# A graph layer with eight experts on one core: other node sets and chunks, later scatters, and a second staging buffer for results

### What is the reference?

```python
N, D, E, X, H = 3125, 256, 53125, 8, 1024
def gnn(x, src, dst, edge_w, weight, bias):
    support = x @ weight
    return segment_sum(support[src] * edge_w[:, None], dst, N) + bias   # dst is sorted
def ffn(x):                                   # one token per node
    logits = x @ Wg + bg
    top_w, top_i = top_k(logits, 2); top_w = softmax(top_w)
    w = sum(one_hot(top_i, X) * top_w[..., None], axis=1)
    out = 0
    for e in range(X):
        out += w[:, e:e+1] * (gelu(x @ W1[e] + b1[e]) @ W2[e] + b2[e])
    return out
x = x + gnn(layernorm(x), src, dst, edge_w, W, b)
x = x + ffn(layernorm(x))
```

### What does the change do?

The sets are cut as (4, 4, 2), (4, 3), (4, 4) blocks, seven chunks and not eight; the first sweep begins after 23 pairs of edges (21 before) and the tiles carry 29 pairs (31 before). Scatters stand later in GpSimd's order. Before the last scatter GpSimd now adds the first four of eight old tiles, the other four come after it, and seven (nine before) are left for the last sweep. The bias is added into `ost` as before, but the weighing writes a second buffer `osw`, from which stores and adds go; in the last sweep the bias step comes first and the weighing at the end of the next tile. The tables of the last sweep are made within tile 15, and the ranking stands one step earlier in its tile.

```diff
-CHUNK_BLOCKS = ((4, 3, 2), (4, 4), (4, 2, 2))
+CHUNK_BLOCKS = ((4, 4, 2), (4, 3), (4, 4))
...
-    PAIRS_AT = (3, 3, 3, 3, 3, 2, 2, 2, 2, 3, 2, 2, 1, 0, 0, 0)
+    PAIRS_AT = (3, 3, 4, 3, 2, 2, 2, 2, 2, 2, 1, 2, 1, 0, 0, 0)
...
-    LINEAR_AT = {v: CHUNKS[L0 + n] for n, v in enumerate((3, 5, 9, 11, 13))}
+    LINEAR_AT = {v: CHUNKS[L0 + n] for n, v in enumerate((3, 4, 8, 13))}
...
-    SEND_AT = [COMPLETE[c.index] + pairs_beside(c) + 1 for c in CHUNKS[:L0 - 1]] + [U0]
-    SEND_AT += [min(HEAD_U[v] + 2 + PAIRS_AT[v] // 2, NP) for v in RANK_AT]
+    SEND_AT = [COMPLETE[0] + pairs_beside(CHUNKS[0]) + 2] + [U0 - 1] * (L0 - 2) + [U0 + 1]
+    SEND_AT += [min(HEAD_U[v] + PAIRS_AT[v] // 2 + (3 if c in [s.last for s in SETS] else 4), NP) for v, c in RANK_AT.items()]
...
-    OLD = ([(7, 8), (6, 9), (5, 10)], [(0,), (1, 14), (2, 13), (3, 12), (4, 11)])
+    OLD = ([(7, 8), (6, 9), (5, 10), (4, 11)], [(0,), (1, 14), (2, 13), (3, 12)])
...
-        ost = sb("ost", [128, TH, D])
+        ost, osw = sb("ost", [128, TH, D]), sb("osw", [128, TH, D])
...
             def add_tile(r):
-                pool.wait_ge(q.ready, (r + 1) * (TH + 1))
+                pool.wait_ge(q.ready, (r + 2) * (TH + 1))
                 pool.sem_inc(s_go, 1)
                 for h in range(TH):
                     pool.indirect_dma_start(out, bass.IndirectOffsetOnAxis(add_i[:, h:h + 1], 0),
-                                            ost[:, h, :], None, compute_op=ALU.add).then_inc(q.added[h], 16)
+                                            osw[:, h, :], None, compute_op=ALU.add).then_inc(q.added[h], 16)
 
             for c, a, z in zip(CHUNKS, [0] + SEND_AT, SEND_AT):
                 gather_pairs(a, z)
+                if c is CHUNKS[-1]:
+                    for h in range(TH):
+                        pool.indirect_dma_start(out, bass.IndirectOffsetOnAxis(pad_i[:, h:h + 1], 0),
+                                                fill[:, h, 0:D], None).then_inc(q.added[h], 16)
+                    pool.wait_ge(s_pads, 16)
+                    for s in SETS[:STILL]:
+                        for d in s.chunks:
+                            pool.wait_ge(ch.stored[d.index], 32)
+                    for h in range(TH):
+                        pool.wait_ge(q.added[h], 16)
+                    for tiles in OLD[0][:2]:
+                        add_old(0, tiles)
                 send(c)
 
-            for h in range(TH):
-                pool.indirect_dma_start(out, bass.IndirectOffsetOnAxis(pad_i[:, h:h + 1], 0),
-                                        fill[:, h, 0:D], None).then_inc(q.added[h], 16)
...
-            for tiles in OLD[0]:
+            for tiles in OLD[0][2:]:
                 add_old(0, tiles)
...
-                    if v in RANK_AT and step == 2:
+                    if v in RANK_AT and step == 1:
                         rank(RANK_AT[v])
...
-            def bias_and_weigh(g, b2_row, weighed):
+            def with_bias(b2_row):
                 V.tensor_tensor(ost[:, :, :], ps_o[:, :].rearrange("p (h d) -> p h d", h=TH), b2_row.to_broadcast([128, TH, D]), ALU.add).then_inc(q.biased, 1)
+
+            def weigh_tile(g, weighed):
...
                 for h in range(TH):
-                    V.tensor_scalar(ost[:, h, :], ost[:, h, :], w_tab[:, bass.ds(g, 1), h], None,
+                    V.tensor_scalar(osw[:, h, :], ost[:, h, :], w_tab[:, bass.ds(g, 1), h], None,
                                     ALU.mult).then_inc(weighed, 1)
...
+            def results_in(r):
+                e = dve.value_load(expert_i[0:1, bass.ds(r, 1)], min_val=0, max_val=X - 1)
+                dve.wait_ge(q.result, r + NV)
+                dve.wait_ge(q.ready, (r + 1) * (TH + 1))
+                with_bias(b2_bc[:, bass.ds(e, 1), :])
 
             def results_to_add(r):
-                g = r + AHEAD
-                e = dve.value_load(expert_i[0:1, bass.ds(r, 1)], min_val=0, max_val=X - 1)
-                dve.wait_ge(q.result, g + 1)
                 for h in range(TH):
                     dve.wait_ge(q.added[h], (r + 1) * 16)
-                V.tensor_copy(add_i[:, :], node_tab[:, bass.ds(g, 1), :].rearrange("p a h -> p (a h)")).then_inc(q.ready, 1)
-                bias_and_weigh(g, b2_bc[:, bass.ds(e, 1), :], q.ready)
+                V.tensor_copy(add_i[:, :], node_tab[:, bass.ds(r + AHEAD, 1), :].rearrange("p a h -> p (a h)")).then_inc(q.ready, 1)
+                weigh_tile(r + AHEAD, q.ready)
...
                 with dve.Fori(first, end) as r:
                     g = r + AHEAD
                     hidden_low(g, 0)
-                    results_to_add(r - 1)
+                    results_in(r - 1)
                     for j in range(1, NQ):
                         hidden_low(g, j)
                     tile_low(g + 1)
+                    results_to_add(r - 1)
```

More of the change, by code:

```diff
@@ L159, in gnn_moe_layer @@
         assert HEAD_U[v] >= COMPLETE[c.index]
-    SEND_AT = [COMPLETE[c.index] + pairs_beside(c) + 1 for c in CHUNKS[:L0 - 1]] + [U0]
-    SEND_AT += [min(HEAD_U[v] + 2 + PAIRS_AT[v] // 2, NP) for v in RANK_AT]
+    SEND_AT = [COMPLETE[0] + pairs_beside(CHUNKS[0]) + 2] + [U0 - 1] * (L0 - 2) + [U0 + 1]
+    SEND_AT += [min(HEAD_U[v] + PAIRS_AT[v] // 2 + (3 if c in [s.last for s in SETS] else 4), NP) for v, c in RANK_AT.items()]
     assert sorted(SEND_AT) == SEND_AT and SEND_AT[-1] == NP
     FILL_AT = ([2 + e for e in range(X)], [11 + e for e in range(X)])
-    OLD = ([(7, 8), (6, 9), (5, 10)], [(0,), (1, 14), (2, 13), (3, 12), (4, 11)])
+    OLD = ([(7, 8), (6, 9), (5, 10), (4, 11)], [(0,), (1, 14), (2, 13), (3, 12)])
     OLD_AT = {1 + n: tiles for n, tiles in enumerate(OLD[1])}
-    OLD_SPANS = [[(5, 8), (8, 11)], [(0, 5), (11, AHEAD)]]
+    OLD_SPANS = [[(4, 8), (8, 12)], [(0, 4), (12, AHEAD)]]
     SWEEP = [range(X) if k % 2 == 0 else range(X - 1, -1, -1) for k in range(len(SETS))]
@@ L475, in store_result @@
                 sp.dma_start(r_d[v * T:(v + 1) * T, :].rearrange("(h p) d -> p h d", p=128),
-                             ost[:, :, :]).then_inc(q.stored, 16)
+                             osw[:, :, :]).then_inc(q.stored, 16)
             def load_old(n):
@@ L498, in _ @@
                     load_tile(first_rows(v + 2))
+                if HEAD_U[v] == NP and HEAD_U[v - 1] < NP:
+                    sp.wait_ge(main.used, RING + NG * GT)
+                    sp.wait_ge(q.stored, v * 16)
+                    load_old(0)
                 if v < AHEAD:
                     store_result(v)
[L501 to L504, removed]
                 if new_sweep:
@@ L624, in add_tile @@
                     pool.indirect_dma_start(out, bass.IndirectOffsetOnAxis(add_i[:, h:h + 1], 0),
-                                            ost[:, h, :], None, compute_op=ALU.add).then_inc(q.added[h], 16)
+                                            osw[:, h, :], None, compute_op=ALU.add).then_inc(q.added[h], 16)
             for c, a, z in zip(CHUNKS, [0] + SEND_AT, SEND_AT):
                 gather_pairs(a, z)
-                send(c)
-            for h in range(TH):
-                pool.indirect_dma_start(out, bass.IndirectOffsetOnAxis(pad_i[:, h:h + 1], 0),
-                                        fill[:, h, 0:D], None).then_inc(q.added[h], 16)
[L634 to L639, removed]
-            for tiles in OLD[0]:
+                if c is CHUNKS[-1]:
[10 more added lines that the diff above has]
+                        add_old(0, tiles)
+                send(c)
+            for tiles in OLD[0][2:]:
                 add_old(0, tiles)
@@ L985, in _ @@
             pe.sem_inc(q.stored, 16)
+            pe.sem_inc(q.ready, TH + 1)
             pe.sem_inc(q.gelu, 4)
@@ L1000, in beside @@
                                 linear(c, b)
-                        if step == NQ + 1:
+                        late = NQ + 1 if halves[1] else NQ + 2
+                        if step == late:
                             for b in halves[0]:
                                 turn(c, b)
-                        if step == NQ + 2:
+                        if step == late + 1:
                             if halves[1]:
@@ L1010, in beside @@
                                 gate(c, b)
-                        if step == NQ + 3:
+                        if step == late + 2:
                             for b in halves[1]:
                                 gate(c, b)
-                    if v in RANK_AT and step == 2:
+                    if v in RANK_AT and step == 1:
                         rank(RANK_AT[v])
@@ L1382, in results_to_store @@
                 dve.wait_ge(q.result, v + 1)
+                if v:
+                    dve.wait_ge(q.weighed, v * TH)
+                with_bias(b2_bc[:, VISITS[v]:VISITS[v] + 1, :])
                 dve.wait_ge(q.stored, (v + 1) * 16)
-                bias_and_weigh(v, b2_bc[:, VISITS[v]:VISITS[v] + 1, :], q.weighed)
+                weigh_tile(v, q.weighed)
+            def results_in(r):
[3 more added lines that the diff above has]
```

(18 more changed lines are left out.)

### Where does the old version spend its time?

How to read it: one execution, slowest core, us unless ns; L and a number is a source line. 1 busy time by engine, 2 the same in 40 slices (tenths; PEclk the granted TensorE clock), 3 DMA queues, 4 the chain that set the end, 5 groups by cost and what they waited for, 6 DMA issues and landing times.

```text
span 1158.7 us, 14805 instructions
## 1 busy us (share of the span) xinstructions
PE 776.8 (67%) x4965; PEld 752.0 (65%) x4965; DVE 440.2 (38%) x1310; ACT 307.1 (27%) x566; POOL 596.4 (51%) x575
## 2 busy tenths in 40 slices
PE   1216648763384287989962962889868786897994
PEld 0216647763374287988952962879768686887894
DVE  6202223320242022446631630355547733555363
ACT  5000100100001103313421320243425443555472
POOL 4675676177155665665376176561712454444332
PEclk9999999999985567668965885887979897999897
DMA  7945775543474346663762563444535583567342
GB/s 199 318 134 160 214 201 146 177 137 104 136 185 137 106 141 201 191 199 108 225 193 83 160 184 92 132 133 146 164 118 159 154 216 46 130 133 192 55 115 41
DMA packets 115742, 175.67 MB, mean 152 GB/s; under 512 B 16024, under 2 KB 91989, under 8 KB 115544
## 3 DMA queue, kind: packets, MB, share of 16 engines
q0 software_dynamic: 35104, 69.22, 23.9%
q1 hardware_dynamic: 56564, 67.20, 19.6%
q10 hardware_dynamic: 24004, 38.39, 10.5%
HBM read 117.41 MB, written 57.29 MB: 151 GB/s over the span
## 4 chain that ended last, share of the span: by engine, by line
PE 35%; issue 21%; DMA 12%; POOL 10%; another core or an unknown queue 9%; DVE 8%; ACT 3%; DVEq 1%; POOLq 1%; ACTq 0%; SPq 0%
PE ps_agg L833 16%; PE ps_o L976 9%; PE ps_h L961 6%; POOL y_d L604 4%; DMA result<-ost,add_i 4%; DMA result<-G,old_i 3%; POOL result L614 3%; DMA G<-xn_d,src_t 2%; POOL G L592 2%; PE ps_g L899 1%; ACT hf L757 1%; DMA xe_int<-in_src 1%; PE ps_y L947 1%; ACT h_hi L760 1%
## 5 line engine op out<-in xcount | busy, mean ns | idle before, releaser
L592 POOL DMA_INDIRECT G<-xn_d,src_t x416 | 414.7, 997 | 208.7 <-issue 124.0
L833 PE MATMUL ps_agg<-S,G 128*128 128x48 f32 x1664 | 297.9, 348 | 173.0 <-issue 113.6
L833 PEld LDWEIGHTS ps_agg<-S,G 128*128 128x128 f32 x1664 | 295.5, 271 | 179.2 <-issue 155.5
L757 ACT ACTIVATE hf<-ps_h,b_t 128x256 f32<-128x256 f32 x240 | 100.5, 470 | 373.5 <-PE ps_h L961 171.7
L604 POOL DMA_INDIRECT y_d<-yr,pos_i x50 | 69.5, 1389 | 209.7 <-DVEq L1269 141.3
L1155 DVE TENSOR_TENSOR S<-iota_w,rel_t 128x192 f32<-128x192 f32 x104 | 36.6, 358 | 353.8 <-PE ps_agg L833 162.2
L961 PE MATMUL ps_h<-y_hi,w_hi 128*128 128x256 f32 x480 | 144.4, 301 | 16.2 <-ACT hf L757 11.0
L976 PE MATMUL ps_o<-w_hi,h_hi 128*128 128x256 f32 x480 | 118.2, 329 | 44.0 <-DVE ost L1374 30.1
L1370 DVE TENSOR_TENSOR h_lo<-hf,h_hi 128x512 fp32r<-128x512 f32 x120 | 81.3, 691 | 159.1 <-ACT h_hi L760 146.8
L961 PE MATMUL ps_h<-y_lo,w_hi 128*128 128x256 f32 x480 | 140.3, 292 | 0.5 <-issue 0.4
L961 PE MATMUL ps_h<-y_hi,w_lo 128*128 128x256 f32 x480 | 140.7, 293 | 0.0
(11 more groups left out here) (168 smaller groups left out, 643.5 us busy)
## 6 DMA issues: line engine op xcount, KB each, us to landing
w_raw<-in_L_ffn_W ACTq DMA_DIRECT2D x36, 1024.0 KB
y_d<-fill SPq DMA_DIRECT2D x46, 647.5 KB
yg<-y_d SPq DMA_DIRECT2D x32, 259.0 KB
G<-xn_d,src_t POOLq DMA_INDIRECT x416
w_raw<-in_L_ffn_W SPq DMA_DIRECT2D x4, 1024.0 KB
r_d<-ost SPq DMA_DIRECT2D x15, 256.0 KB
G<-r_d SPq DMA_DIRECT2D x15, 256.0 KB, 5.7
x_sb<-in_x SPq DMA_DIRECT2D x5, 560.0 KB
```

The source lines that it names most:

```text
L592: pool.indirect_dma_start(G[:, k, :], None, xn_d, bass.IndirectOffsetOnAxis(src_t[:, n, c:c + 1], 0)).then_inc(main.gathered[n % NR], 16)
L757: nc.scalar.activation(hf[:, j % 2, m, :], ps_h[:, j % 2, m * T:(m + 1) * T], ACT.Gelu, bias=b1_t[:, e * KH + c:e * KH + c + 1]).then_inc( ...
L833: return nc.tensor.matmul(ps_agg[:, k // GT % 2, m * WIN:(m + 1) * WIN], G[:, k, m * 128:(m + 1) * 128], S[:, k, :], start=start, stop=stop)
```

### How fast was the old version?

| | before |
|---|---|
| time, median of 3 runs | 1166.54 us (1161.09 to 1166.87) |
| the profiled execution: time, span | 1160.46 us, 1158.7 us |
| TensorE / GpSimd busy | 776.8 us (67%) / 596.4 us (51%) |
| VectorE / ScalarE busy | 440.2 us (38%) / 307.1 us (27%) |
| first gather issued; first tile's first long run of matmuls | 35.79 us; 369.77 us |
| first tile's result leaves PSUM; tile 15's; the last one | 431.48 us; 914 to 937 us; 1146.37 us |
| results of tiles 0 to 5 leave PSUM | 431.48, 472.48, 509.25, 547.23, 574.78, 642.98 us |
| results leave PSUM in the last sweep, once old tiles are done | 1098.84, 1111.56, 1123.41, 1136.17 us |
| the same at its start | 936.88, 966.24, 979.81, 992.54, 1008.46 us |
| mean granted clock of TensorE, 35-362, 550-640, 920-1159 us | 0.97, 0.72, 0.89 |

### What happened to the run time?

New time over old: 0.9564, so faster.

The changed kernel takes 1112.0 us (median of 10 runs, 1096.88 to 1118.9) against 1161.1 us for the kernel before in the same series (1144.67 to 1167.43): ratio 0.9564, 95% interval 0.9494 to 0.9634, 49 us less. The ratio leaves out executions more than 1.5% above the fastest of their kernel, so it is not the quotient of the two medians. The profiled execution took 1110.46 us, its span is 1108.7 us, 50.0 us less than before.

A forecast was written before the change was run, and what follows sets the result against it. The prediction took GpSimd's program order, idle whenever a scatter came up before VectorE had the places, to bound the kernel where the change acts. It summed 1166.5 - 25 - 20 + 8 to about 1130 us, range 1098 to 1160.

The forecast's parts named there:

- 25 us from the sweeps: Sweeps with sums: later scatters remove some 50 of 71 us of GpSimd idle, half taken back; minus 25 us.
- 20 us from the last sweep: Last sweep: a second buffer lets PSUM empty at once, saving 20 of TensorE's 30 us of waiting.
- 8 us given back: Last chunk: four blocks, not two; four more scatter DMAs and old adds precede the last sweep's first tile; plus 8 us.
- The first tile starts later, but with more sums done: nothing.: First stage: first tile starts 20 to 25 us later, with two to three pairs more done, worth as much; counted nothing.
- in one clause: Last sweep: fewer old tiles come after the last scatter; no size of its own.
- the wrong row: Last sweep: VectorE waits 42.2 us for the previous add before emptying PSUM, and TensorE waits 30.1 us for that.

### Why was the prediction right, and where steps missed?

The main cause: two changes in the order of GpSimd's indirect DMAs make all of the gain that can be told from the noise. Later scatters in the two sweeps alone took the kernel before to 0.9735 of its time; the new order of the old tiles' adds alone to 0.9859; both together to 0.9600 (interval 0.9545 to 0.9655), where the whole change measured 0.9564 (0.9494 to 0.9634). The other node sets, the second buffer and the earlier ranking have no measurable part in it.

The prediction gave 1130 us, 1098 to 1160, as 25 us from the sweeps, 20 us from the last sweep and 8 us given back. Measured were 1112.0 us. In the profiled executions the changed kernel is 37 us ahead where the sums end, gives back 16 in tiles 13 to 15, and gains 28 in the last sweep: all three terms were too small.

- *The first tile starts later, but with more sums done: nothing.* It held as far as it can be seen: the first result came 20.4 us later, and a kernel without that delay, with the old sets and both new orders, can't be told from the change (0.9600 and 0.9564).
- *GpSimd's idle time ahead of three scatters (71 us) makes tiles long; later scatters save 25 us.* The mechanism was right and the size somewhat too small. With later scatters alone the three waits fell to 18.5 us and the whole time by about 31 us (35.3 us at the end of the sweeps in the profiled execution, the fastest of its four). Half of the idle time taken away was expected to be lost; it was about two fifths. The prediction showed the mechanism on one tile of 68 us; with later scatters that tile took 34.3 us, but the one ahead of it 51.5 (27.6 before). That TensorE then sets the pace is seen in the changed kernel: GpSimd waits 75.6 us for a free place in the ring (42.5 before).
- *The other sets.* Nothing was predicted for them apart from the start and the last chunk. With the new sets, putting the scatters back gave 0.9651 against 0.9564, intervals that overlap, and 49.9 us of idle time ahead of the three scatters against 71.4 with the old sets. That the sets remove a part of the same idle time fits this but is not shown.
- *Last chunk of four blocks, with old adds ahead of it: 8 us back.* The size was half of what was measured: tiles 13 to 15 took 76.9 us and not 61.3. The adds ahead of the last scatter make about 4 us of it (4.5 us with the new order of adds alone, 3.6 on top of later scatters). In the changed kernel the scatter's places lay ready for 5.6 us while old adds were still being issued, and TensorE waited 11.9 us for the next tile's rows, 5.8 before. The other 11 us or so go with the new sets: all three kernels that have them took 76 to 77 us there, the five with the old sets 61 to 66. Which part of the longer chunk costs them was not tried.
- *The second buffer empties PSUM at once, and gains 20 of TensorE's 30 us.* This step failed. The buffer alone gained 3.8 us of the last sweep and, taken out of the changed kernel, cost 4.7, with no measurable change of the whole time either way. TensorE's wait for the emptied PSUM did go (30.1 to 5.1 us), but its wait for the next expert's weights rose from 2.9 to 24.2 us: in VectorE's program the wait for the same adds stands a few instructions later (40.8 us, 42.2 before), and the split of the weights stands behind that. What shortened the last sweep by 23.2 us, from 221.8 to 198.6, was the other order of the old adds with one buffer: eight adds and not twelve behind the last scatter, and fewer in the sweep. The prediction named that too, in one clause, but took the time from the wrong row: a row that says "VectorE waits for the add" names the add's queue as the cause, not the buffer.

That the total came out in the range was partly luck: the 20 us that the buffer did not bring came from the adds, and where the prediction gave back 8 us too little, it gained 12 us too little in the sweeps and 8 in the last sweep.

Why the adds don't overlap: in this program each group of old adds waits until the one before has landed, as two groups can add to the same output rows; in the changed kernel one such wait was 4.27 us. The Trainium skill, "DMA: Bandwidth & Descriptors", section "Rules for kernel authors", says that an accumulating DMA beside another access of the same bytes can lose a write, and to wait for the earlier one's semaphore; no run here took that wait away.

Left open: how much of the order's gain comes from the four old tiles added ahead of the last scatter, how much from the one old pair fewer in the last sweep, and whether loading the old tiles back one store sooner has a part in it, was not tried apart; nor was an earlier load of the old tiles, for which GpSimd waited 61.8 us in the changed kernel.

### What carries over to other kernels?

Where one engine issues gathers, scatters and adds in one fixed order, look at the idle time ahead of each item and move items that come up before their input is ready behind work that is ready: 53 us less of such idle time gave about 31 us here. Before adding a buffer, ask whether the engine that waits will only wait for the same thing a few instructions later, with something else queued behind it: shorten the queue that is waited for first. Two changes may remove the same idle time, so try each alone and both together: here the two orders alone give 0.9598 by multiplying, and together they measured 0.9600.

### What was not expected of the hardware?

The mean granted clock of TensorE in the last sweep was 0.90 before and 0.89 with two buffers alone, when TensorE was idle 46 to 48 us of that stage, and 0.93 to 0.95 in the five kernels with the new order of adds, when it was idle 28 to 30 us. TensorE's busy time for the same 14 tiles was 173.5 us before and 165.8 us in the change, so that the stage gained more than the stalls taken away. That shorter stalls raised the clock is not shown: with later scatters alone TensorE was idle 48.9 us of that stage, and the clock was 0.92 and the busy time 170.1 us, as with the new order alone (170.3 us). Each figure is of one execution.
